# The first two pairs split their own mixing matrices; the split of all 16 goes behind the first step

## The diff under test

Pairs 0 and 1 now load their matrices as float32 straight from the input into a zeroed buffer `mix_p` and split them there. The load of all matrices comes behind the first unit and x loads, their split behind step 0 on ScalarE and VectorE, the store to `wm` behind the first block load on SP, and the mixes of step 2 wait for that store. The two id transfers are issued from ScalarE's queue, so that SP begins with x. The input of the matrices is laid out in its plain order on the host. A memset of `mix_p` is added on VectorE.

```diff
+            def load_first_mix(q):
+
+                for b in range(2):
+                    e = sp.value_load(idr_i[0:1, bass.ds(2 * q + b, 1)], min_val=0, max_val=NC - 1)
+                    src = wc_in[bass.ds(e, 1), :, :, :].rearrange("a c t d -> (a c) t d")
+                    dst = mix_p[b * S:(b + 1) * S, q, :].rearrange("p (t d) -> p t d", t=2)[:, :, b * S:(b + 1) * S]
+                    sp.dma_start(dst, src).then_inc(s_mp, 16)
+                    again = mix_p[(1 - b) * S:(2 - b) * S, q, b * S:(b + 1) * S]
+                    sp.dma_start(again, wc_in[bass.ds(e, 1), :, 0, :].rearrange("a c d -> (a c) d")).then_inc(s_mp, 16)
+                sp.sem_inc(s_wc[q], 64)
...
             def load_mix(i, q):
...
+                if isinstance(i, int) and i == 0 and q == 2:
+                    sp.wait_ge(s_mst, 16)
                 wait(sp, s_u, i, 4, q - 3)
...
-            sp.dma_start(idr_i[:, :], ids_in.to_broadcast([P, NB])).then_inc(s_ids, 16)
-            sp.dma_start(idc_i[0:NB, :], ids_in.rearrange("a b -> b a")).then_inc(s_ids, 16)
-
             sp.dma_start(group_cols(0, 0, PT2), x_in[0, :, 0:PT2]).then_inc(s_x_first, 16)
-            sp.dma_start(mix_f, wc_in).then_inc(s_mf, 16)
             for n in range(2):
                 load_chunk(n)
             sp.dma_start(bias[:, :], bias_in).then_inc(s_bias, 16)
-            for n in range(2, 5):
+            for n in range(2, 6):
                 load_chunk(n)
             sp.wait_ge(s_ids, 32)
-            sp.wait_ge(s_zero, 1)
-            for n in range(5, K):
+            sp.wait_ge(s_zero, 2)
+            load_first_mix(0)
+            for n in range(6, K):
                 load_chunk(n)
             sp.dma_start(group_cols(0, PT2, PT2), x_in[0, :, PT2:GR]).then_inc(s_x[0], 16)
-            sp.wait_ge(s_ml, 1)
-            sp.dma_start(wm.rearrange("(g e) c h t d -> (e c) g (h t d)", e=2),
-                         mix_s.rearrange("p e h n -> p e (h n)")).then_inc(s_mst, 16)
-            sp.wait_ge(s_mst, 16)
-            load_mix(0, 0)
-            load_mix(0, 1)
+            load_first_mix(1)
             for n in range(2):
                 sp.sem_inc(s_us[n], 16)
             load_unit(0, 0)
             load_x(0, 1)
+            sp.dma_start(mix_f.rearrange("p (g n) -> p g n", g=8),
+                         wc_in.rearrange("(g e) c t d -> (e c) g (t d)", e=2)).then_inc(s_mf, 16)
             load_unit(0, 1)
             for n in range(K, NCH):
                 load_chunk(n)
             load_block(0)
+            sp.wait_ge(s_ml, 1)
+            sp.dma_start(wm.rearrange("(g e) c h t d -> (e c) g (h t d)", e=2),
+                         mix_s.rearrange("p e h n -> p e (h n)")).then_inc(s_mst, 16)
...
+            def first_mix_hi(q):
+                act.wait_ge(s_mp, 64 * (q + 1))
+                nc.scalar.activation(mix[:, q, 0, :, :, :].rearrange("p t b n -> p (t b n)"), mix_p[:, q, :], Copy,
+                                     scale=SC).then_inc(s_mph, 1)
+            act.dma_start(idr_i[:, :], ids_in.to_broadcast([P, NB])).then_inc(s_ids, 16)
+            act.dma_start(idc_i[0:NB, :], ids_in.rearrange("a b -> b a")).then_inc(s_ids, 16)
             x_hi(0, 0)
             for n in range(K):
                 chunk_hi(n)
-                if n == 1:
-                    act.wait_ge(s_mf, 16)
-                    nc.scalar.activation(mix_s[:, :, 0, :], mix_f.rearrange("p (e n) -> p e n", e=8), Copy,
-                                         scale=SC).then_inc(s_mh, 1)
+            first_mix_hi(0)
             x_hi(0, 1)
...
+                if isinstance(i, int) and i == 0 and q == 0:
+                    first_mix_hi(1)
+                    mixes_hi()
...
+            v.memset(mix_p.rearrange("p c n -> p (c n)"), 0.0).then_inc(s_zero, 1)
...
-            link(dve_copy(1, CNT, trps[0:NC, 0:1]))
             for b in range(2):
                 x_lo(0, 0, b)
+            link(dve_copy(1, CNT, trps[0:NC, 0:1]))
...
+                if isinstance(i, int) and i == 0 and q == 0:
+                    first_mix_lo(1)
+                    mixes_lo()
...
-                wait(pe, s_wc[q], i, 64, 64)
+                if isinstance(i, int) and i == 0 and q < 2:
+                    pe.wait_ge(s_mpl, q + 1)
+                else:
+                    wait(pe, s_wc[q], i, 64, 64)
```

More of the change, by code:

```diff
@@ L156, in build @@
         wst = y_flat[:, 0:8 * P].bitcast(F32)
+        mix_p = y_flat[:, 48 * P:56 * P].bitcast(F32).rearrange("p (c n) -> p c n", c=2)
         wtm = y_flat[:, 8 * P:16 * P].bitcast(F32)
@@ L260, in build @@
         s_mst = sem("mixes_stored")
+        s_mp, s_mph, s_mpl = sem("first_mixes_loaded"), sem("first_mixes_hi"), sem("first_mixes_lo")
         s_qk, s_qkh, s_qkl = sem("qk_done"), sem("qk_hi"), sem("qk_lo")
@@ L730, in chunk_hi, with mixes_hi @@
                 nc.scalar.activation(hi, src, Copy, scale=SW).then_inc(s_wh, 1)
+            def first_mix_hi(q):
+                act.wait_ge(s_mp, 64 * (q + 1))
+                nc.scalar.activation(mix[:, q, 0, :, :, :].rearrange("p t b n -> p (t b n)"), mix_p[:, q, :], Copy,
+                                     scale=SC).then_inc(s_mph, 1)
+            def mixes_hi():
+                act.wait_ge(s_mf, 16)
+                nc.scalar.activation(mix_s[:, :, 0, :], mix_f.rearrange("p (e n) -> p e n", e=8), Copy,
+                                     scale=SC).then_inc(s_mh, 1)
+            act.dma_start(idr_i[:, :], ids_in.to_broadcast([P, NB])).then_inc(s_ids, 16)
+            act.dma_start(idc_i[0:NB, :], ids_in.rearrange("a b -> b a")).then_inc(s_ids, 16)
             x_hi(0, 0)
@@ L969, in _ @@
             dve.wait_ge(s_cst, 9)
-            dve.wait_ge(s_zero, 5)
+            dve.wait_ge(s_zero, 6)
             link(v.tensor_copy(cols[0:NB, 2:3], idc_i[0:NB, :]))
@@ L1046, in chunk_lo, with first_mix_lo, mixes_lo @@
                                        op1=ALU.subtract).then_inc(s_wl, 1)
-            link(dve_copy(1, CNT, trps[0:NC, 0:1]))
+            def first_mix_lo(q):
+                dve.wait_ge(s_mph, q + 1)
+                v.scalar_tensor_tensor(out=mix[:, q, 1, :, :, :].rearrange("p t b n -> p (t b n)"), in0=mix_p[:, q, :],
+                                       scalar=SC, in1=mix[:, q, 0, :, :, :].rearrange("p t b n -> p (t b n)"),
+                                       op0=ALU.mult, op1=ALU.subtract).then_inc(s_mpl, 1)
+            def mixes_lo():
+                dve.wait_ge(s_mh, 1)
+                v.scalar_tensor_tensor(out=mix_s[:, :, 1, :], in0=mix_f.rearrange("p (e n) -> p e n", e=8), scalar=SC,
+                                       in1=mix_s[:, :, 0, :], op0=ALU.mult, op1=ALU.subtract).then_inc(s_ml, 1)
             for b in range(2):
                 x_lo(0, 0, b)
+            link(dve_copy(1, CNT, trps[0:NC, 0:1]))
             for n in range(K):
@@ L1054, in _ @@
                     link(dve_copy(2, UPTO, trps[0:NC, 0:1]))
[L1055 to L1058, removed]
+            first_mix_lo(0)
             for b in range(2):
@@ L1661 @@
         "ids_in": a["itok_B_0_15"].reshape(1, NB),
-        "wc_in": np.stack([wc, wc.transpose(0, 2, 1)], axis=2).reshape(8, 2, S, 2 * S).transpose(1, 2, 0, 3).reshape(P, 16 * S),
+        "wc_in": np.stack([wc, wc.transpose(0, 2, 1)], axis=2),
         "wqkv_in": chunked(a["L0_attn_Wqkv"]),
```

## The program it belongs to

```python
# x: (128, 64, 1024); ids: (128,), each 0 to 15; weights: (16, 64, 64)
W = weights[ids]                                  # each batch's own mixing matrix
z = einsum('bct,bcd->bdt', x, W)                  # mixes the 64 rows of a batch
q, k, v = split(z @ Wqkv + bqkv)                  # heads of 256
x = x + softmax(q k^T / 16) v @ Wo + bo
y = einsum('bsi,boi->bso', x, cond2_weight[ids])  # 16 matrices of 1024 x 1024
x = x + y @ W.T + b + routed_lora(y)
```

## Where the time went without the edit

| | kernel before |
|---|---|
| median of 3 runs | 2232.46 us (2230.0 to 2233.01) |
| profiled execution | 2233.79 us, span 2232.2 us |
| PE / VectorE / ScalarE busy, share of span | 98% / 65% / 48% |
| last of the first x @ Wqkv product ends | 21.81 us |
| first mixing product starts on PE | 25.51 us |
| SP issues unit 0 / unit 1 / unit 2 / unit 3 | 28.55 / 29.52 / 49.64 / 52.31 us |
| granted TensorE clock, 0 to 26 / 26 to 61 / 61 to 85 us | 1.00 / 0.90 / 1.00 |
| four steps of the first phase, once regular | 48.3 us |

### One profiled run, no edit

One profiled execution on the slowest core, in us unless ns is written; L12 is line 12 of the kernel. 1 busy time (PEld: TensorE's weight loads), 2 busy tenths in 40 slices (PEclk: granted clock), 3 DMA queues, 4 the chain that ended last, 5 costly groups with the idle time before them and its releaser, 6 DMA issues.

```text
span 2232.2 us, 90088 instructions
## 1 busy us (share of the span) xinstructions
PE 2180.0 (98%) x35930; PEld 1945.8 (87%) x35930; DVE 1461.2 (65%) x3685; ACT 1068.7 (48%) x2707; POOL 60.2 (3%) x128
## 2 busy tenths in 40 slices
PE   6999999999999989999999999999999999999998
PEld 3666676667766669999999999999999999999998
DVE  6888888888888855555555555555555555555555
ACT  5777777777777743322432333233224323332342
POOL 3000000000000000000000000000000000000000
PEclk9999999999999999999999999999999999999999
DMA  7688788887878694313133233113313314331303
GB/s 250 244 315 294 272 314 286 302 284 285 284 272 300 241 328 171 116 41 134 59 115 115 78 116 115 57 61 116 115 59 134 116 40 152 116 116 51 124 22 115
DMA packets 162922, 375.24 MB, mean 168 GB/s; under 512 B 63072, under 2 KB 80608, under 8 KB 132704
## 3 DMA queue, kind: packets, MB, share of 16 engines
q1 hardware_dynamic: 152544, 298.73, 37.7%
q0 software_dynamic: 10112, 72.36, 8.7%
HBM read 228.95 MB, written 142.08 MB: 166 GB/s over the span
## 4 chain that ended last, share of the span: by engine, by line
PE 80%; DMA 6%; DVE 5%; SPq 4%; issue 3%; ACT 2%; DVEq 0%; ACTq 0%
PE bank L1516 21%; PE bank L1406 11%; PE bank L1518 11%; PE bank L1561 9%; PE bank L1563 9%; PE bank L1562 9%; DMA stage<-w_in 6%; PE bank L1363 2%; PE bank L1365 2%; PE bank L1364 2%; DVE over L1142 1%; PE bank L1531 1%; PE bank L1576 1%; PE bank L1577 1%; SPq L429 1%
## 5 line engine op out<-in xcount | busy, mean ns | idle before, releaser
L1516 PE MATMUL bank<-xs,w 128*128 128x128 f16 x8192 | 626.6, 219 | 2.3 <-DVE xs L1037 2.3
L1406 PE MATMUL bank<-w,xs 128*128 128x512 f16 (+1 forms) x3072 | 555.9, 328 | 3.0 <-DVE w L1045 2.9
L1516 PEld LDWEIGHTS bank<-xs,w 128*128 128x128 f16 x8192 | 476.6, 98 | 2.7 <-issue 2.5
L1406 PEld LDWEIGHTS bank<-w,xs 128*128 128x128 f16 x3072 | 289.8, 98 | 165.4 <-issue 7.6
L1518 PE MATMUL bank<-xs,w 128*128 128x64 f16 x8192 | 407.1, 193 | 1.2 <-issue 1.1
L1561 PE MATMUL bank<-y,wf 128*128 128x128 f16 x2048 | 348.1, 219 | 2.0 <-ACT us L902 2.0
L1563 PE MATMUL bank<-y,wf 128*128 128x128 f16 x2048 | 348.0, 219 | 0.0
L1562 PE MATMUL bank<-y,wf 128*128 128x128 f16 x2048 | 348.0, 219 | 0.0
L875 ACT ACTIVATE over<-bank 128x256 f32<-128x256 f32 x256 | 95.7, 374 | 525.1 <-PE bank L1518 525.1
L1518 PEld LDWEIGHTS bank<-xs,w 128*128 128x128 f16 x8192 | 336.6, 98 | 1.5 <-issue 1.5
L877 ACT CAST y<-over 128x256 f16<-128x256 f32 x256 | 103.7, 405 | 282.6 <-DVE over L1221 282.6
(11 more groups left out here) (185 smaller groups left out, 4020.6 us busy)
## 6 DMA issues: line engine op xcount, KB each, us to landing
w<-ws POOLq DMA_DIRECT2D x68, 1024.0 KB, 6.8
stage<-w_in SPq DMA_DIRECT2D x64, 1024.0 KB, 8.1
ws<-wf SPq DMA_DIRECT2D x64, 1024.0 KB, 6.9
xr<-x_in SPq DMA_DIRECT2D x31, 1024.0 KB, 9.3
x<-xr SPq DMA_DIRECT2D x31, 1024.0 KB, 4.4
xr<-x SPq DMA_DIRECT2D x124, 256.0 KB, 3.8
out<-xr SPq DMA_DIRECT2D x124, 256.0 KB, 2.4
wk<-y SPq DMA_DIRECT2D x16, 448.0 KB, 5.5
```

Of the source, the lines that this page charges most:

```text
L1406: e = mm(zps[q % 2][h][:, 0:hi - lo], lhs, rhs[:, k, lo:hi], start=(k == 0 and lhs is a and rhs is wq_h), stop=(k == K - 1 and lhs is b))
L1516: mm(both, hi[:, k, c], x_k, start=(k == 0), stop=False)
```

## Measured

New time over old: 1.0014, so close to no change.

The changed kernel takes 2235.56 us (median of 20 runs, 2231.59 to 2240.11), the kernel before 2232.39 us in the runs beside them: a ratio of 1.0014, 95% interval 1.0008 to 1.0020. That is 3.2 us slower, inside the range given and within 0.2% of the kernel before.

What follows compares the result with a forecast made beforehand. SP's queue was taken to bound the start-up; step 0's 11.4 us gain would be lost waiting for unit 2, with step 2 0.2 to 1.3 us later and perhaps a microsecond of lowered clock: 2234 us, range 2227 to 2239.

Steps and rivals of the forecast that it cites:

- The wait for the first unit in step 0 goes, and step 0 ends 11.4 us earlier, at 33.3 us: Start-up: first weight unit issued near 15.5, first conversion moves from 34.05 to about 22.6, step 0's end from 44.7 to 33.3.
- The splits end near 36 us, the store takes 5.55 us, the mix loads 8.3, unit 2 goes out near 50.9: SP's queue before step 2: store ends at 41.5, eight mix loads follow, third unit's load near 50.9 against 49.64 before.
- Step 2 starts 0.2 to 1.3 us later: Start of step 2: third unit's transfer of 8.2 to 9.3 us puts it at 59.1 to 60.2, against 58.94.
- PE idles some 14 us before step 2, and that may cost about a microsecond by the clock: PE before step 2: some 14 us idle may lower the clock, costing about a microsecond, as from 26 to 61 us.
- The shift is kept: From step 2 on: steps follow each other without slack, so its start 0.2 to 1.3 us later carries through.
- The strongest way to a faster kernel: Third unit: empty queue, split 2 us sooner, 5 us transfer; step 2 near 54, time 2227; chance of faster 0.23.

## Looking back

### Why the prediction was right

The prediction was 2234 us, between 2227 and 2239, with no clear difference as the likeliest outcome: it held that the earlier start would be lost in the wait for the third weight unit. That is what happened.

**The main cause.** The change made the first two of 64 steps earlier (step 0's q and k were converted at 26.20 us instead of 34.05) and gained nothing by it, because step 2 cannot start before weight unit 2 has landed, and that came at 59.28 us instead of 58.94. SP is one queue in program order. It issues unit 2's load behind the mix loads of steps 2 and 3, and these now wait for a store of all 16 split matrices that cannot go out before step 0 is done. ScalarE's wait for that unit grew from 2.85 to 10.79 us. With that load, and the store of unit 0 that goes with it, issued ahead of the store of the matrices (the load at 31.78 us) and nothing else altered, the kernel took 2224.11 us, 11.2 us less than the 2235.34 of the change repeated and 8.9 us less than the kernel before: the early gain was real, and this order hid it.

**Why 3 us slower and not equal.** Two terms. Unit 2 landed 0.34 us later (0.5 in a second trace). And PE idled 9.55 us before the first scores of step 2, the granted clock fell to 0.50, and step 2 began at the lower of its two levels, where twelve matmuls took 3.04 us instead of 1.95: from unit 2's landing to the first store of x1 it took 26.2 us (26.6 in the second trace) instead of 24.8. With 40 filler matmuls put into the wait the clock stayed at 1.00, the twelve took 1.95 us, that stretch took 24.8 us again, and the time fell from 2235.34 to 2233.55 us. In the traces the two terms make 1.75 and 2.34 us; the medians of the first 20 runs differ by 3.2 us, those of the repetition by 2.4. The interval of the 3.2 us, 1.8 to 4.5, holds the second and about reaches the first; no further cost was found in them. The kernel before had its own idle stretch of PE, 7.86 us in front of step 0, with a clock of 0.52 behind it (36 to 40 us), but there its chain of waits ran through SP's queue and not through PE, up to the issue of unit 2.

The Trainium skill, in "TensorE: Matmul & The Clock Gate", section "What's actually happening", says that "the default state is throttled, and activity releases the throttle"; the traces agree, with 0.50 behind the idle stretch and 1.00 where useless matmuls filled it.

**The steps of the prediction.**

- *The wait for the first unit in step 0 goes, and step 0 ends 11.4 us earlier, at 33.3 us.* Right in kind, too large: it ended at 35.2, 9.5 us earlier. Its first conversion was put at 22.6 and came at 26.20, 7.9 us earlier and not 11.4; the step itself then took 9.0 us instead of 10.6. The estimate took the first x @ Wqkv product to end sooner, with x as the first transfer; it took 9.94 us as before but began later, and ended at 23.25 us instead of 21.81. The ids, issued from the other queue beside x and the weights, took 6.7 us to land instead of 4.4; VectorE's sorting ahead of x's low half and SP's next loads both waited for them. The first unit went out at 18.08, not 15.5.
- *The splits end near 36 us, the store takes 5.55 us, the mix loads 8.3, unit 2 goes out near 50.9.* It went out at 51.11, but the agreement within 0.2 us is luck, since two errors cancel: the splits ended at 38.4, 2.4 us late, and the store took 3.29 us, at a time when the transfers of the core moved 45 GB/s (36 to 40 us). The mix loads took 8.0. The terms as written add up to 49.8 for the end of the mix loads, where the prediction puts the next issue at 50.3; the half microsecond is not explained there, and 0.84 us did pass between the store's landing and the first mix load.
- *Step 2 starts 0.2 to 1.3 us later.* It was 0.34.
- *PE idles some 14 us before step 2, and that may cost about a microsecond by the clock.* It idled 9.55 us, and that cost 1.4 to 1.8: the one term of the slowdown that was too small, and most of it.
- *The shift is kept.* It is, for the 1.6 us of the changed kernel up to its unit load at 669.71 us, and for the 9 us of the kernel with the early load (8.6 at its load at 659.45). Behind that load single executions shift by up to two microseconds against each other, either way, and only the medians tell.
- *The strongest way to a faster kernel*, a unit 2 that lands in 5 us from an empty queue behind a split that ends 2 us sooner: the split ended later, and the unit took 8.14 us, with a store in front of it and a second store and load behind.

**What a half cure does.** With unit 0's store and unit 2's load moved only ahead of the mix loads (the load issued at 41.49), that load shared the transfer engines with an x load and a store and took 12.83 us, and the mixes behind it took 8.75 us to land, against 2.74 with the load issued at 31.78. Step 2 won 4.2 us, the kernel 3.1 (2232.23). The Trainium skill, in "DMA: Bandwidth & Descriptors", section "Queues, rings and completion order", says that each engine takes a queue's descriptors in ring order; the small mix loads that landed three times as late behind 2 MB agree with it.

**What the kernel before could win by order alone.** With the same half move it took 2232.96 us against 2232.95. There was little to win in it: its step 1 ended at 55.7 us, 3 us before unit 2 came. The full move was not run in it.

### What to carry to other kernels

When a start-up is shortened, look up what the third step waits for, and when the instruction that starts that transfer is issued: a queue in program order carries a delay from a matter of no hurry to one that is urgent. Put a big load ahead of a wait it does not depend on, into a time when nothing urgent follows it in the queue; put merely ahead of small urgent loads, it delays them instead. And count an idle stretch of TensorE twice if TensorE is on the path behind it, once for the wait and once for the low clock (here 1.4 to 1.8 us behind 9.55 us without work).

### What the runs showed of the hardware

The same 1 MB unit load took 8.1 us in the regular order, 9.5 us issued at 31.78, and 12.83 us among an x load, a store and small loads. The id transfer of 0.5 KB took 4.4 us from SP's queue as one of the first transfers, and 6.7 us from ScalarE's queue beside the bulk loads: another queue did not make it quicker, and whether the queue or the company cost the 2.3 us was not separated. The store of all matrices took 5.55 us in the kernel before, 3.29 us in the changed one, 24 us later, and 4.28 us at the same place with unit 2's load ahead of it.
